# Attention: the row-sum logarithm, its exponentials and the output scaling moved one step later on ScalarE and VectorE

## The diff under test

The loop gets one more turn. The three operations of a complete group are taken up in step n with n - LAG - 1 a multiple of 16, and no longer in step n with n - LAG a multiple of 16. In the group these are i = 9 and i = 8. Their place inside the step is kept: on ScalarE behind E and the absolute value, ahead of PT's exponential; on VectorE last. TensorE's order is not touched, and no instruction is added or removed.

```diff
                     key(0)
-                    for n in range(NS + LAG + 1):
+                    for n in range(NS + LAG + 2):
...
                         m = n - LAG
-                        if m >= 1 and m % GT == 0:
-
-                            act.wait_ge(ph["pv"], m)
+                        done = m - 1
+                        if done >= 1 and done % GT == 0:
+
+                            act.wait_ge(ph["pv"], done)
                             act.activation(bank[SUM][:, :], bank[SUM][:, :], ACT.Ln).then_inc(ph["rz_ready"], 1)
-                            act.wait_ge(ph["rz_ready"], 3 * (m // GT) - 2)
-                            if m > GT:
-                                act.wait_ge(ph["scaled"], m // GT - 1)
+                            act.wait_ge(ph["rz_ready"], 3 * (done // GT) - 2)
+                            if done > GT:
+                                act.wait_ge(ph["scaled"], done // GT - 1)
...
                     maximum(0)
-                    for n in range(NS + LAG + 1):
+                    for n in range(NS + LAG + 2):
...
-                        m = n - LAG
+                        m = n - LAG - 1
                         if m >= 1 and m % GT == 0:
                             gm = m // GT - 1
                             dve.wait_ge(ph["pv"], m)
```

## The computation

```python
q, k, v = (proj(Wq, bq), proj(Wk, bk), proj(Wv, bv))     # 16 heads of 32
scores = jnp.einsum('bhqd,bhkd->bhqk', q, k) / math.sqrt(hd)
...
entropy = -jnp.sum(jnp.exp(logp) * logp, axis=-1, keepdims=True)
...
smoothness = -jnp.abs(scores[..., 1:] - scores[..., :-1]).mean(axis=-1, keepdims=True)
...
attn = jax.nn.softmax(scores, axis=-1)                   # scores with the adjustments
out = jnp.einsum('bhqk,bhkd->bhqd', attn, v)
...
return out @ Wo.T + bo
```

## Where the time went without the edit

| quantity | value |
|---|---|
| median of 3 runs | 1901.19 us (1896.21 to 1904.54) |
| the profiled execution | 1889.23 us, span 1887.5 us |
| TensorE busy / VectorE / ScalarE | 1586.2 (84%) / 1184.5 (63%) / 875.2 (46%) us |
| L759, logarithm of SUM | 16 times, 582 ns each, from 246.2 to 893.7 us |
| ScalarE idle just before L759 | 35.4 us in all, ended by L595 each time |
| L952, scaling of OUT | 16 times, 692 ns each |
| VectorE idle just before L952 | 72.3 us in all, ended by L764 |
| L742, absolute value of the differences (ScalarE) | 585 ns each |

### Profiler output for the unedited kernel

One profiled execution on the slowest core, in us unless ns is written; L12 is line 12 of the kernel. 1 busy time (PEld: TensorE's weight loads), 2 busy tenths in 40 slices (PEclk: granted clock), 3 DMA queues, 4 the chain that ended last, 5 costly groups with the idle time before them and its releaser, 6 DMA issues. The chain is left out here.

```text
span 1887.5 us, 19570 instructions
## 1 busy us (share of the span) xinstructions
PE 1586.2 (84%) x6352; PEld 1008.5 (53%) x6352; DVE 1184.5 (63%) x2179; ACT 875.2 (46%) x1796; POOL 385.2 (20%) x299
## 2 busy tenths in 40 slices
PE   0148889989999989988899999778787788899998
PEld 0124333333334333332688888557565556788886
DVE  6946776677777676683354554777677677444453
ACT  3615665666666666675121121463746555122211
POOL 3611112111211111110010110544343444010110
PEclk9988778989999999999899999889888889999999
DMA  7773344344433444440710000000000000500000
GB/s 242 239 169 50 52 73 51 51 51 73 52 51 51 74 56 52 56 62 1 296 44 0 1 1 1 1 1 0 1 1 1 1 1 1 206 23 1 23 23 23
DMA packets 53541, 101.64 MB, mean 54 GB/s; under 512 B 4908, under 2 KB 17964, under 8 KB 53440
## 3 DMA queue, kind: packets, MB, share of 16 engines
q1 hardware_dynamic: 53440, 100.40, 25.3%
HBM read 48.59 MB, written 13.63 MB: 33 GB/s over the span
## 5 line engine op out<-in xcount | busy, mean ns | idle before, releaser
L1061 PE MATMUL bank<-ffn_nH,ffn_wf 128*128 128x512 f32 x768 | 301.5, 393 | 12.2 <-DMA ffn_wf<-ffn_q 12.2
L1061 PE MATMUL bank<-ffn_nL,ffn_wf 128*128 128x512 f32 x768 | 301.2, 392 | 0.0
L1120 ACT ACTIVATE ffn_sg<-bank,col 128x512 f32<-128x512 f32 x96 | 66.2, 690 | 408.8 <-PE bank L1061 408.8
L1151 DVE SCALAR_TENSOR_TENSOR ffn_h<-bank,col,ffn_sg 128x512 f32<-128x512 f32 x96 | 72.1, 751 | 272.5 <-PE bank L1061 272.5
L557 PE MATMUL bank<-att_Ds,att_Qs 96*128 96x512 f32 x256 | 170.5, 666 | 63.7 <-ACT bank L742 41.1
L917 DVE SCALAR_TENSOR_TENSOR att_E<-bank,att_nmax,att_E 128x512 f32<-128x512 f32 x256 | 190.2, 743 | 38.4 <-ACT att_E L737 37.8
L770 ACT ACTIVATE att_PT<-bank,coef 128x512 f32<-128x512 f32 x256 | 174.4, 683 | 50.8 <-PE bank L574 50.3
L844 DVE TENSOR_REDUCE att_nmax<-bank 128x1 f32<-128x512 f32 x256 | 174.1, 680 | 31.5 <-PE bank L547 31.1
L737 ACT ACTIVATE att_E<-bank,att_nmax 128x512 f32<-128x512 f32 x256 | 174.6, 682 | 40.5 <-DVE att_nmax L844 40.5
L1061 PEld LDWEIGHTS bank<-ffn_nH,ffn_wf 128*128 128x128 f32 x768 | 145.6, 190 | 43.1 <-DMA ffn_wf<-ffn_q 12.8
L1061 PEld LDWEIGHTS bank<-ffn_nL,ffn_wf 128*128 128x128 f32 x768 | 145.7, 190 | 30.4
(11 more groups left out here) (153 smaller groups left out, 3106.6 us busy)
## 6 DMA issues: line engine op xcount, KB each, us to landing
ffn_wf<-ffn_q SPq DMA_DIRECT2D x24, 768.0 KB, 11.8
att_Ks<-att_tmp SPq DMA_DIRECT2D x48, 256.0 KB, 9.8
att_Qs<-att_tmp SPq DMA_DIRECT2D x48, 256.0 KB, 5.6
att_Ds<-att_tmp SPq DMA_DIRECT2D x48, 256.0 KB, 14.0
ffn_q<-setup_q SPq DMA_DIRECT2D x12, 768.0 KB, 4.3
X<-x SPq DMA_DIRECT2D x8, 1024.0 KB, 15.6
out<-X SPq DMA_DIRECT2D x16, 256.0 KB, 2.1
setup_stage<-w_gate SPq DMA_DIRECT2D x12, 256.0 KB, 3.0
```

What stands on the lines that cost most here:

```text
L1061: mm = pe.matmul(bank[2 * j + i % 2][:, :], w[:, k, :], part[:, k, :], start=(k == 0 and part is ph["nH"]), stop=(k == KT - 1 and part is ...
```

## A guess before measuring

Attention was taken as a ring of TensorE (busiest, 84%), ScalarE and VectorE; 0 to 5 us lost over 13 groups against gains of 1 and up to 1.8 us netted about 2 us slower, forecast as no change: 1903 us, range 1889 to 1916.

## Measured

Slower: a run takes 0.58% more time than it did.

The changed kernel took 1910.51 us, the median of 4 runs (1909.95 to 1912.05). The kernel before took 1898.96 us beside it (4 runs, 1896.21 to 1904.54). The ratio is 1.0058, with a 95% interval of 1.0032 to 1.0085: slower by 11 to 12 us, or 0.7 us for each of the 16 groups. On a second chip the same pair gave 1.0100 (1.0076 to 1.0124), about 19 us or 1.2 us a group. The two profiled executions are 21 us apart (spans 1887.5 and 1908.5 us), because the one of before was among its quicker ones; they are read here for where the time went, and the timed runs for how much. Lengths of a group further down, each from one execution, are so somewhat too far apart where they are set against the kernel before.

The account below looks back on a forecast made before the run.

Parts of the forecast that it names:

- no change as the likeliest case: Whole kernel: time within 0.5% of before, chance 0.58; the net of about 2 us slower lay inside the runs' spread.
- that case: Whole kernel: slower by over 0.5%, chance 0.22.
- the wait is moved more than removed: Group's end on ScalarE: one step later the logarithm stands behind the absolute value, which needs the difference matmul; following PT exponential pays.
- ScalarE 0.7 us later, VectorE 1.1 us: Group's end with a projection: following PT exponential at 530.1 against 529.43; VectorE, held by the scaling, about 1.1 us later.
- the sum: Group's end with a projection: difference matmul ends about 527.5, plus 0.8 absolute value, 1.8 logarithm and exponentials, gives PT at 530.1.
- TensorE has spare work over that time and passes on 0 to 0.4 us a group: Groups with a projection: TensorE's spare work absorbs most of the delay; over 13 groups 0 to 5 us lost.
- 1.0 and 1.8 us of gains: Attention: 1 us gained over 2 or 3 groups without a projection, up to 1.8 us in one tail group.
- The groups without a projection and the tail: Group ends without projection: following PT at 249.5 against 249.94, 0.4 us gained each; one tail group, no statistics left, up to 1.8.
- The strongest way to slower: 13 groups with a projection: VectorE's whole 1.1 us goes on to TensorE, 14 us, 1915 us; slower by over 0.5% had 0.22.
- The rival to faster: Group ends: TensorE's idle time before L574 simply goes, 12 us, time 1889 us; faster by over 0.5% had chance 0.2.

## Afterwards

### Why the prediction was half right: the wait was seen, its price was not

The forecast was 1903 us, within 1889 to 1916, no change as the likeliest case. The measured 1910.51 us (1898.96 before, beside it) lies in the range, but the kernel is slower by 0.58%, and by 1.0% on a second chip; that case had a chance of 0.22.

**The main cause.** ScalarE takes its instructions in order. The logarithm and the two exponentials (1.8 us) stood before the absolute value that waits for the next difference matmul, and ran while TensorE did a projection and that matmul. The change put them behind it. ScalarE's idle time before the absolute value rose from 122.7 to 164.5 us, and the next exponential of probabilities, now another 1.8 us behind that wait, made TensorE wait 0.79 us. VectorE's sum, held up by the late scaling, made it wait another 0.63 us, against 0.41 before. With ScalarE's three operations back in their step, and VectorE's scaling left late, the idle time was 121.7 us, a group 46.09 us against 46.03 before and 47.80 changed, and the kernel took 1896.11 us against 1893.02. With them in the old step but behind the exponential of that step, and VectorE's scaling still late, it took 1893.51 us against 1894.36, where the changed kernel took 1912.94 on the same chip. Those two kernels differ on ScalarE alone.

**That the wait is moved more than removed, as the logarithm comes to stand behind the difference matmul: right.** ScalarE's idle time before the logarithm went from 35.4 to 1.5 us, and 41.8 us more turned up before the absolute value.

**ScalarE 0.7 us later, VectorE 1.1 us: right in kind, too small.** Counted from the group's last sums, the following exponential came at 5.70 us (575.89 less 570.19) and comes at 6.85 (590.08 less 583.23), 1.15 us later. VectorE had done the same work 5.99 us after the sums and now has at 7.61, 1.6 us later. Part of the miss is a reading: the sum lets the difference matmul end at about 527.5 us, but its row (527.01, 0.80 us) ends at 527.81, and with that the sum gives 1.0 us for ScalarE. For VectorE's 1.1 us the prediction shows no row.

**That TensorE has spare work over that time and passes on 0 to 0.4 us a group: this step failed.** Behind the difference matmul that ScalarE waits for, it had the next probability and score matmuls, the second half of the projection and one more difference matmul; then it stood idle. By the timed runs a group grew by 0.7 us, and by 1.2 us on the second chip. In the profiled executions, one of each kernel and the one of before a quick one (1889.23 us, where the median is 1898.96), it grew by 1.77 us in the middle of the loop, of which 1.00 us is idle time. The forecast of 2 us slower had even taken this term at its top, 5 us in all, against 1.0 and 1.8 us of gains.

**The clock: a term that the sum did not have.** The rest of those 1.77 us, 0.86 us a group, is 1.71 us more at half clock, 1.2 instead of 2.4 GHz; four projection matmuls took 3.26 us instead of 1.98. Over the whole attention loop it is the larger part, 15.4 of 24.2 us, where idle time is 8.5. It also came with a delay of another kind: with 0.8 us of matmuls added to the kernel before, at nearly the same idle time, 1.70 us more at half clock came along, and a group grew by 1.74 us. But with the three operations behind the exponential in the old step, the time at half clock rose by 1.14 us a group with neither more idle time nor more work, though this is one execution against one. So a delay may not be all that sets it. The Trainium skill, "TensorE: Matmul & The Clock Gate", section "A second HAM failure mode: psum-queue depth-cycling", says that small idle times between groups of matmuls can make the clock swing between its two levels. The swing and its two levels are in these traces; but filling one idle stretch with work only moved the half clock to another place, at the same 6.83 us a group, so here the nearest idle stretch does not set its amount. What does, these runs leave open.

**The groups without a projection and the tail: right, and small.** Two groups in the loop end with no projection beside them, and each gained 0.3 us up to the third difference matmul behind the last sums (6.39 instead of 6.67 us, and 6.40 instead of 6.66); the forecast was 0.4 us each, for 2 or 3 groups. The tail gained 2.0 us (up to 1.8 forecast).

**The strongest way to slower** was 1.1 us a group passed on whole, 14 us, 1915 us in all. Its size was near (11.6 us measured, 18.6 on the second chip), but it named VectorE. With VectorE's scaling one more step late, behind the sum that it had held up, the kernel took 1905.47 us against 1893.02, ratio 1.0072, and a group stayed at 47.80 us. What VectorE's part costs is not settled: with ScalarE's part put back the ratio is 1.0030 with an interval of 1.0007 to 1.0052, which leaves it a share, and in the other kernel with only VectorE's scaling a step late, ScalarE's work being in its old step, it is 1.0006 (0.9989 to 1.0023). ScalarE late with VectorE in its old place was not run.

**The rival to faster,** TensorE's idle time at this place simply going, was tried nearly as put by the order behind the exponential in the old step: the idle time before the probability matmul fell from 12.3 to 5.8 us, and the time did not move (ratio 1.0006). TensorE waited 5.1 us more before the difference matmul instead (68.8 us against 63.7), and the time at half clock rose from 5.12 to 6.26 us a group.

### What to carry to other kernels

Before work is put later in an engine's order to end a wait, look for the next instruction on that engine that waits, and for what the other engine does meanwhile: short work just ahead of a wait is hidden by it, and the same work just behind it comes on top. Here the difference was one step of the loop, 1.8 us of ScalarE work, and 0.6 to 1.0% of the whole kernel. The wait that looks worth ending may be worth nothing: in the changed kernel the 35.4 us before the logarithm all but went (1.5 us), and TensorE gained none of it. And where TensorE's granted clock swings, a forecast from waits and work alone can be too small, as in the two kernels here with a delay added; look at the time at half clock beside the idle time.

### What was not expected of the hardware

- By the traces, 0.8 us of added matmuls made a group 1.74 us longer in the kernel before (0.9 to 1.7 us by the timed runs), and none longer in the changed one, where they filled idle time (47.80 us both times).
- Five kernels with idle times from 4.69 to 5.59 us and full-clock work from 38.6 to 39.7 us a group all came to between 47.77 and 47.80 us; time at half clock, 6.8 to 8.0 us, made up the rest. The changed kernel on a second chip, at 48.42 us, shows that it is no fixed length.
- Less idle time on TensorE than in the changed kernel was twice paid for by more at half clock: 0.45 us less against 1.14 us more a group with VectorE's scaling later still, and 0.42 against 1.14 with ScalarE's three operations behind the exponential of the late step as well.
- Nearly two thirds of the time that the change cost in the traced attention loop is the clock (15.4 of 24.2 us), though no instruction was added.
